# Feed-forward attention: output products by pairs of heads, and a copy ahead of the last reciprocal

### Which function is being tuned?

```python
def _causal_attention(nx, Wqkv, bqkv, Wo, bo):
    B, S, D = nx.shape
    qkv = nx @ Wqkv + bqkv
    q, k, v = jnp.split(qkv, 3, axis=-1)
    q = q.reshape(B, S, N_HEADS, HEAD_DIM)
    ...
    scores = jnp.einsum('bqhd,bkhd->bhqk', q, k) / jnp.sqrt(jnp.float32(HEAD_DIM))
    causal = jnp.tril(jnp.ones((S, S), bool))
    scores = jnp.where(causal, scores, jnp.finfo(scores.dtype).min)
    attn = jax.nn.softmax(scores, axis=-1)
    out = jnp.einsum('bhqk,bkhd->bqhd', attn, v).reshape(B, S, D)
    return out @ Wo + bo
```

### What does the change do?

`group_outputs` takes a pair as well, and does the products of two heads instead of four. Eight calls stand where four did, each one behind the transposes of the same pair of the next group. Three of the five one-matmul fillers in the loop are dropped. The copies wait for the products of their own pair two groups back. On VectorE the copy of pair 0 of the last group moves in front of the last reciprocal.

```diff
-            def group_outputs(g):
+            def group_outputs(g, p):
 
                 pe.wait_ge(f_vsb, NT)
-                for hh in range(4):
-                    pe.wait_ge((g_pT0, g_pT1)[hh // 2], g + 1)
+                pe.wait_ge((g_pT0, g_pT1)[p], g + 1)
+                for hh in (2 * p, 2 * p + 1):
                     for t in range(NT):
                         c = (t * FG + g) * FV_STEP - FD * g + 32 * hh
                         last = pe.matmul(PS[32 * hh:32 * hh + 32, OB, 0:P], fv[:, c:c + 32],
...
             group_scores(2, 0)
             group_probs(1, 0)
-            group_outputs(0)
+            group_outputs(0, 0)
             group_scores(2, 1)
             group_probs(1, 1)
-            keep_clock(pe, 1, bank(QK_BANK[3]))
+            group_outputs(0, 1)
             group_scores(3, 0)
             group_probs(2, 0)
-            keep_clock(pe, 1, bank(QK_BANK[3]))
+            group_outputs(1, 0)
             group_scores(3, 1)
             group_probs(2, 1)
-            group_outputs(1)
+            group_outputs(1, 1)
             group_probs(3, 0)
-            keep_clock(pe, 1, bank(QK_BANK[3]))
+            group_outputs(2, 0)
             group_probs(3, 1)
-            group_outputs(2)
+            group_outputs(2, 1)
             pe.wait_ge(g_rd, FG - 1)
             pe.wait_ge(g_rd3, 1)
             pe.matmul(PS[:, SB, 0:P], frd[:].rearrange("p h g d -> p (h g d)"), ident,
                       start=True, stop=True).then_inc(g_F, 1)
-            group_outputs(3)
+            for p in range(2):
+                group_outputs(3, p)
...
             def group_copy(g, p):
 
                 act.wait_ge(g_PT, 2 * g + p + 1)
-                wait(act, g_O, g - 1)
+                wait(act, g_O, 2 * (g - 2) + p + 1 if g >= 2 else 0)
...
             group_copy(2, 1)
+            group_copy(3, 0)
             dve.wait_ge(g_exp, 4 * FG)
             dve.reciprocal(frd[:, :, FG - 1, :], fden[:, FG - 1, :].unsqueeze(2).to_broadcast([P, 4, FD]))\
                .then_inc(g_rd3, 1)
-            group_copy(3, 0)
             dve.wait_ge(g_frT, 1)
-            dve.wait_ge(g_O, FG)
+            dve.wait_ge(g_O, 2 * FG)
             dve.tensor_tensor(foT[:], PS[:, OB, 0:P], frT[:], ALU.mult).then_inc(g_oT, 1)
```

More of the change, by code:

```diff
@@ L1098, in group_copy @@
                 dve.wait_ge(g_PT, 2 * g + p + 1)
-                wait(dve, g_O, g - 1)
+                wait(dve, g_O, 2 * (g - 2) + p + 1 if g >= 2 else 0)
                 dve.tensor_copy(fpT[:, g % 2, 4 * p:4 * p + 4, :].rearrange("p a b -> p (a b)"), bank(PT + p))\
```

### Where does the old version spend its time?

One profiled execution on the slowest core, in us unless ns is written; L12 is line 12 of the kernel. 1 busy time (PEld: TensorE's weight loads), 2 busy tenths in 40 slices (PEclk: granted clock), 3 DMA queues, 4 the chain that ended last, 5 costly groups with the idle time before them and its releaser, 6 DMA issues.

```text
span 134.6 us, 3088 instructions; the slowest of 8 cores (133.6 to 134.6 us)
## 1 busy us (share of the span) xinstructions
PE 125.4 (93%) x1152; PEld 89.6 (67%) x1152; DVE 88.5 (66%) x229; ACT 69.8 (52%) x173; POOL 79.5 (59%) x86
## 2 busy tenths in 40 slices
PE   6999999999999998999999999979989999999980
PEld 2377569987888577566667756644645565699970
DVE  0449999999697736436967967574299872376331
ACT  3042777856863537553353450500498975377640
POOL 3215957999998998899699599934203421020001
PEclk9999999999999999999999999999999999999998
DMA  3899999920000599950000000000000000000000
GB/s 80 163 283 275 301 301 314 300 99 2 0 2 5 156 288 274 309 229 5 0 0 5 0 5 0 0 5 0 0 2 0 0 0 5 0 7 0 0 0 19
DMA packets 5342, 11.56 MB, mean 86 GB/s; under 512 B 848, under 2 KB 2256, under 8 KB 5328
## 3 DMA queue, kind: packets, MB, share of 16 engines
q1 hardware_dynamic: 4896, 10.85, 26.6%
q10 hardware_dynamic: 432, 0.52, 1.5%
HBM read 11.31 MB, written 0.07 MB: 85 GB/s over the span
## 4 chain that ended last, share of the span: by engine, by line
PE 62%; DVE 13%; issue 12%; POOL 9%; ACT 3%; POOLq 0%; DVEq 0%; ACTq 0%
PE PS L578 7%; PE PS L117 7%; PE PS L621 7%; PE PS L483 5%; PE PS L519 4%; DVE xrd L1047 4%; PE PS L693 4%; PE PS L634 3%; POOL kT L1207 3%; POOL kT L1205 3%; PE PS L472 3%; PE PS L463 3%; PE PS L509 2%; ACT f_hi L913 2%; PE PS L704 2%
## 5 line engine op out<-in xcount | busy, mean ns | idle before, releaser
L892 ACT ACTIVATE arena_x<-PS 128x1024 f32<-128x1024 f32 x16 | 15.5, 1022 | 16.7 <-PE PS L578 16.7
L1043 DVE TENSOR_SCALAR arena_x<-arena_x 128x1024 f32<-128x1024 f32 x16 | 15.4, 980 | 10.6 <-ACT arena_x L892 10.6
L117 PE MATMUL PS<-idle 128*128 128x512 bf16 x51 | 15.8, 446 | 1.3 <-POOL idle L1210 1.3
L578 PE MATMUL PS<-qS,kT 32*128 32x256 f32 x256 | 16.1, 387 | 0.7 <-POOL kT L1207 0.3
L621 PE MATMUL PS<-arena_x,xv 128*32 128x256 f32 x256 | 15.4, 381 | 0.4 <-DVE arena_x L1043 0.4
L578 PEld LDWEIGHTS PS<-qS,kT 32*128 32x128 f32 x256 | 12.6, 184 | 4.2 <-issue 3.1
L1227 POOL TENSOR_TENSOR arena_a<-arena_a 128x512 f32<-128x512 f32 x8 | 10.3, 1282 | 6.1 <-DVE arena_a L1006 6.0
L621 PEld LDWEIGHTS PS<-arena_x,xv 128*32 128x32 f32 x256 | 8.0, 110 | 6.6 <-DVE arena_x L1043 1.2
L960 ACT ACTIVATE k_t<-PS,arena_a 128x128 f32<-128x128 f32 x32 | 9.1, 368 | 5.2 <-PE PS L765 5.2
L1260 POOL TENSOR_TENSOR xs_b<-arena_x 128x512 f32<-128x512 f32 x6 | 9.7, 1630 | 3.5 <-DVE arena_x L1043 3.5
L1260 POOL TENSOR_TENSOR xs<-arena_x 128x512 f32<-128x512 f32 x8 | 11.3, 1438 | 0.6 <-DVE arena_x L1043 0.6
(11 more groups left out here) (174 smaller groups left out, 286.0 us busy)
## 6 DMA issues: line engine op xcount, KB each, us to landing
arena_a<-in_experts SPq DMA_DIRECT2D x8, 514.0 KB, 10.2
arena_a<-in_pack SPq DMA_DIRECT2D x2, 512.0 KB, 9.4
arena_x<-in_pack SPq DMA_DIRECT2D x4, 256.0 KB, 10.2
arena_a<-in_pack SPq DMA_DIRECT2D x3, 256.0 KB, 9.7
xwq<-in_pack SPq DMA_DIRECT2D x1, 512.0 KB, 12.0
x_wo<-in_pack SPq DMA_DIRECT2D x1, 512.0 KB, 12.7
f_wqk<-in_pack SPq DMA_DIRECT2D x1, 512.0 KB, 12.7
fc_b<-in_fc_b SPq DMA_DIRECT2D x1, 512.0 KB, 12.9
```

The source lines that it names most:

```text
L117: pe.matmul(o, idle[:, 0:P], idle[:], start=True, stop=True)
L578: last = pe.matmul(PS[:, SB + i, c * S:(c + 1) * S], kT[r, n, part, ks], qS[r, n % 2, part * S:(part + 1) * S], start=(part == 0), stop=(p ...
L892: act.activation(xp[:, s % 2, 2 * m:2 * m + 2, :, :].rearrange("p i c n -> p (i c n)"), PS[:, SB + 2 * m:SB + 2 * m + 2, :].rearrange("p a ...
L1043: dve.tensor_scalar(p, p, CLIP_LO, CLIP_HI, ALU.max, ALU.min).then_inc(x_clip, 1)
```

### How fast was the old version?

| | before |
|---|---|
| median of 3 runs | 136.45 us (136.4 to 136.51) |
| the profiled execution's own time | 136.38 us |
| its span, slowest core | 134.6 us (cores: 133.6 to 134.6) |
| granted TensorE clock, by core | 0.993 to 1.0 |
| TensorE busy | 125.4 us (93%) |
| VectorE busy | 88.5 us (66%) |
| ScalarE busy | 69.8 us (52%) |

### Did it help?

The edit cost 0.51% of the run time.

The kernel became slower: 137.01 us (136.94 to 137.25, 5 runs) against 136.43 us (136.23 to 136.51, 5 runs) for the kernel before, a ratio of 1.0051 with a 95% interval of 1.0039 to 1.0062. The forecast was 136.13 us.

What follows compares the result with a forecast made beforehand. ScalarE's exponentials were taken to set the pace; of 0.63 us of fillers removed, about 0.3 us becomes waiting, and a shorter last visit saves 0.3 us from 136.45: forecast 136.13 us, 8 in 10 between 135.8 and 136.42.

Steps and rivals of the forecast that it cites:

- What bounds the stretch: ScalarE's exponentials, so the last one still ends near 109.75 us: Late in the loop: ScalarE's exponentials set the pace, an earlier TensorE doesn't help there; last exponential still ends near 109.75 us.
- Halving each visit makes it 0.30 us: TensorE's output products: each visit, 0.59 us for a whole group, falls to about 0.30 us for a pair.
- A half fits into the slack of the filler that it replaces, 0.09 us more: TensorE in the loop: a half visit is 0.09 us longer than the 0.21 us filler it replaces, and slack takes that.
- Half a visit less ahead of the transpose of the reciprocals saves 0.3 us: TensorE after the last transposes: products of 0.30 instead of 0.59 us remain; reciprocals' transpose and all behind move up 0.3 us.
- The copy in front of the last reciprocal is harmless: VectorE at the loop's end: copy from about 109.62 to 110.25, reciprocal until about 110.6, needed only near 110.8 us.
- Each half visit adds no wait: TensorE's output products: each half follows transposes that already waited for the same copy, so no wait is added.
- The way to the other side: the granted clock falls: TensorE idles 0.1 to 0.3 us without fillers, clock falls to half speed, 137.2 us; slower by over 0.2% had chance 0.10.

### Why was the prediction wrong?

The cause of the loss: TensorE's output products cost nearly the same for two heads as for four (0.57 us against 0.59), because the heads write to different 32-partition strips and run side by side, and the four steps of one head's own chain, which are as many for two heads, set the length. The change doubled the number of visits ahead of the transpose of the reciprocals from three to six and so added 6 x 0.57 - 3 x 0.59 = 1.65 us to TensorE, for 0.64 us of fillers removed. From the scores of the third group to the last projection every core took 9.86 to 9.88 us instead of 9.11 to 9.13. With the pairs put together again, and all else of the change left in, the kernel took 136.40 us, like the 136.41 us of the kernel before measured beside it; with the change it took 137.01.

- *What bounds the stretch: ScalarE's exponentials, so the last one still ends near 109.75 us.* Right for the kernel before, wrong for the kernel after. With whole visits and without three of the fillers, TensorE waits 0.26 and 0.28 us for ScalarE where two of the fillers had been, and the time doesn't move. But the margin was small: TensorE waited just 0.11 us beside its fillers, so together with them there was about 0.75 us to hide extra work in, and 1.65 us came. The last exponential ended at 110.15 us, 0.29 later when counted from the start of the stretch, and ScalarE's wait for transposes ahead of its exponentials had grown from 0.21 to 0.44 us.
- *Halving each visit makes it 0.30 us.* This is the step that failed. The forecast divided 0.59 us by two because half the instructions were left, as if they ran one behind the other. The records show four steps in either case, 0.11 to 0.13 us apart, with four matmuls started in each step before and two after. The halves measured 0.57 us. What makes the steps of one head wait for one another (its weights, its moving data or its output) no run shows.
- *A half fits into the slack of the filler that it replaces, 0.09 us more.* It followed from the same number and fell with it: 0.36 us more than each of three fillers, and the visits that were only halved saved 0.02 us each. TensorE became the engine that sets the pace; ScalarE's idle time after its last exponential grew from 0.81 to 1.28 us, and the last transposes started 0.58 us behind that exponential instead of 0.14.
- *Half a visit less ahead of the transpose of the reciprocals saves 0.3 us.* It saved 0.02. The idea of a shorter last visit was sound, the cut was the wrong one: cut by key tile, with all four heads side by side in each visit and half of a head's chain, a visit takes 0.36 us, and the kernel took 135.99 us, 0.9973 of the kernel before (0.9960 to 0.9985).
- *The copy in front of the last reciprocal is harmless.* Right, but with TensorE so late the test was an easy one. The copy started at 110.27 and the reciprocal ended at 111.22 (the forecast had the copy's end at 110.25 and the reciprocal's at about 110.6), and TensorE came to it at 111.89. With the order put back alone the reciprocal ended 0.76 us earlier, and the kernel took 137.19 us.
- *Each half visit adds no wait.* Nothing speaks against it: the chain from 103.64 us on is TensorE at work, with no piece of waiting up to the last products. But the copies had more time to be ready than the forecast gave them.
- *The way to the other side: the granted clock falls.* It didn't happen; the clock is 1.00 on all eight cores from 103.5 to 113.5 us after the change. The kernel became slower in another way, which the forecast didn't have. The price of this rival was added up a little too high: 1 us on top of 136.13 is 137.1, not 137.2. That the measured 137.01 lies near it is chance.

The number could have been had ahead of time. In the trace of before, 16 matmuls with 32 columns of weights take 0.59 us, and four transposes with 128 columns take as long. The starts of the 16 come in four steps of four, 13 ns apart within a step and 0.11 to 0.13 us from step to step. That tells that four of them run side by side; what the members of a step have in common has to be asked before such a block is cut.

### What carries over to other kernels?

Here small matmuls that fill different column strips of the array ran side by side, and a block lasted as long as the chain within one strip, however many strips were filled. Cut such a block along the chain (the contraction, here the key tiles), so that every piece still fills all strips, and not across the strips; and count for each piece what comes with every visit, here 0.13 to 0.15 us. Before work is split to fill another engine's waits, compare what the split adds with those waits, fillers included: here 1.65 us against about 0.75. Cut by key tile, the same number of visits added 0.38 us, and it stayed hidden.

### What did the runs show of the hardware?

- The starts seem to be interleaved across heads, though the kernel's code has all of one head's matmuls ahead of the next head's. The records don't name the head, but the counts fit this: four steps of four starts for four heads with two key tiles, four of two for two heads, two of four for four heads with one key tile. Within a step the starts are 13 ns apart for whole groups and pairs, 7 ns in the cut by key tile.
- After the last start of a visit, 0.20 us pass before the next full-width matmul starts (110.843 to 111.045, and 111.683 to 111.885), against 0.11 between the steps. The Trainium skill, "TensorEngine Tiling (Array Packing)", section "Key Properties", says that changing the tiling mode drains TensorE. The 0.20 us agree with that, but no run here separates such a drain from the length of the last matmul itself, and the two full-width instructions of the transpose of the reciprocals, between which nothing changes, start 0.21 us apart as well (111.045 and 111.259).
